# Linear-attention stage: projection and convolution joined into one plan step, and the second gates product moved

**Profile.** One profiled execution on the slowest core, in us unless ns is written; L12 is line 12 of the kernel. 1 busy time (PEld: TensorE's weight loads), 2 busy tenths in 40 slices (PEclk: granted clock), 3 DMA queues, 4 the chain that ended last, 5 costly groups with the idle time before them and its releaser, 6 DMA issues. The chain is left out here.

```text
span 6391.8 us, 88406 instructions
## 1 busy us (share of the span) xinstructions
PE 5689.2 (89%) x33302; PEld 2898.8 (45%) x33302; DVE 3942.1 (62%) x6471; ACT 2809.9 (44%) x4462; POOL 1043.2 (16%) x703
## 2 busy tenths in 40 slices
PE   4999996788959999958999988879999989997999
PEld 1333333444437777742222256653333433334666
DVE  5767774773357777738889722237767777674412
ACT  2656664321113333326777733324444444443333
POOL 0000000220002222211111000003333333242000
PEclk8999997788969999988999989989999999998999
DMA  3211110000021111012111100000000000001000
GB/s 75 44 31 32 32 19 11 0 0 12 0 48 34 28 27 29 16 37 38 31 29 33 16 28 1 1 18 11 11 11 15 11 11 14 8 15 37 4 4 7
DMA packets 119846, 132.59 MB, mean 21 GB/s; under 512 B 44730, under 2 KB 68074, under 8 KB 119098
## 3 DMA queue, kind: packets, MB, share of 16 engines
q1 hardware_dynamic: 119420, 126.95, 9.7%
HBM read 103.47 MB, written 22.07 MB: 20 GB/s over the span
## 5 line engine op out<-in xcount | busy, mean ns | idle before, releaser
L521 DVE TENSOR_REDUCE l_max_parts<-l_p 128x2 f32<-128x1024 f32 x512 | 602.8, 1220 | 219.8 <-PE l_p L497 179.8
L3064 DVE TENSOR_REDUCE wide_max_parts<-wide_p 128x2 f32<-128x1024 f32 x512 | 614.3, 1220 | 161.9 <-PE wide_p L2968 149.4
L667 ACT ACTIVATE attn_w<-l_p 128x512 f32<-128x512 f32 x1024 | 554.1, 596 | 363.8 <-PE l_p L657 275.5
L667 ACT ACTIVATE attn_w<-rot_p 128x512 f32<-128x512 f32 x1024 | 550.5, 597 | 263.1 <-PE rot_p L649 260.8
L521 DVE TENSOR_REDUCE rot_max_parts<-rot_p 128x2 f32<-128x1024 f32 x512 | 601.6, 1218 | 87.4 <-PE rot_p L497 85.2
L2079 PE MATMUL caus_p<-caus_x_one,big 128*128 128x129 f32 x4608 | 640.0, 286 | 13.0 <-ACT big L2139 13.0
L2139 ACT ACTIVATE big<-caus_p 128x512 f32<-128x512 f32 (+3 forms) x768 | 344.9, 489 | 632.8 <-PE caus_p L2065 483.1
L2079 PEld LDWEIGHTS caus_p<-caus_x_one,big 128*128 128x128 f32 x4608 | 590.0, 198 | 50.3 <-ACT big L2139 14.3
L2474 ACT ACTIVATE moe_hidden<-moe_experts,moe_b 128x512 f32<-128x512 f32 x512 | 351.5, 687 | 514.2 <-PE moe_experts L2462 514.2
L2987 PE MATMUL wide_p<-wide_q,wide_k 64*128 64x512 f32 x2048 | 530.7, 597 | 0.0
L3162 ACT ACTIVATE attn_w<-wide_p 128x1024 f32<-128x1024 f32 x342 | 349.6, 1024 | 362.0 <-PE wide_p L2987 360.8
(11 more groups left out here) (513 smaller groups left out, 8240.1 us busy)
## 6 DMA issues: line engine op xcount, KB each, us to landing
wide_inverse<-inverse_rows SPq DMA_DIRECT2D x64, 256.0 KB, 3.9
l_q_stack<-q_parts SPq DMA_DIRECT2D x288, 32.0 KB
l_k_stack<-k_parts SPq DMA_DIRECT2D x288, 32.0 KB
caus_q_stack<-q_parts SPq DMA_DIRECT2D x288, 32.0 KB
caus_k_stack<-k_parts SPq DMA_DIRECT2D x288, 32.0 KB
rot_q_stack<-q_parts SPq DMA_DIRECT2D x288, 32.0 KB
rot_k_stack<-k_parts SPq DMA_DIRECT2D x288, 32.0 KB
big<-in_L_ffn_W SPq DMA_DIRECT2D x32, 256.0 KB, 6.0
```

The lines of the kernel that those rows point to most:

```text
L521: self.nc.vector.tensor_reduce(self.max_parts[:, 2 * p:2 * p + 2, n, half], pair[:, :, 0:self.width(n, half)], AX.X, ALU.max).then_inc(*se ...
L667: self.nc.scalar.activation(self.exps[t % len(self.exps)], bank, ACT.Exp).then_inc(*self.exped.up())
L3064: nc.vector.tensor_reduce(max_parts[:, :, n, h], side, AX.X, ALU.max).then_inc(*maxed.up())
```

**Old kernel.**

| what | us |
|---|---|
| median of 3 runs | 6393.6 (6390.19 to 6401.36) |
| the profiled execution, its own time | 6393.6 |
| its span in the profile | 6391.8 |
| the linear-attention stage in the trace | about 1100 to 1445 |
| VectorE busy from 1155 to 1220 | 58.66 of 65 |
| TensorE busy from 1155 to 1220, at a mean granted clock of 0.79 | 51.92 of 65 |
| TensorE busy from 1100 to 1155, at a mean granted clock of 0.56 | 39.07 of 55 |
| VectorE from the first scan of batch 0 to the end of `more_gates` of part 1 (1157.3 to 1167.7) | 10.4 |
| one ScalarE copy of a projection (128x1024) | 1.01 |

**Task.**

```python
mixed = jnp.einsum('btd,cd->btc', x, W_qkv)
c = conv_general_dilated(mixed.transpose(0, 2, 1), conv_w, padding=[(K - 1, 0)],
                         feature_group_count=CONV_DIM)          # K = 4 taps
mixed = jax.nn.silu(c).transpose(0, 2, 1)
q, k, v = jnp.split(mixed, [d_, 2 * d_], axis=-1)               # then split in heads
z = einsum(x, W_z)
beta = sigmoid(einsum(x, W_b))
g = -jnp.exp(A_log) * jax.nn.softplus(einsum(x, W_a) + dt_bias)
q, k = _l2norm(q) * HD ** (-0.5), _l2norm(k)
def step(S, inp):
    S = S * jnp.exp(g_t)[..., None, None]
    S = S + jnp.einsum('bhd,bhv->bhdv', k_t, v_t * b_t[..., None])
    o_t = jnp.einsum('bhd,bhdv->bhv', q_t, S)
out = out * lax.rsqrt(var + 1e-06) * jax.nn.silu(z)
return jnp.einsum('btd,ed->bte', out, W_out)
```

**Change tried.** A projection was a step of its own in the plan (`mix`), and its convolution (`conv`) another, placed later. Now both carry the name `conv`: at that one place in the list TensorE multiplies, ScalarE copies and VectorE convolves. The lists of the front and of the start are rearranged to match: k_root and silu of q come one place later, gates_turn one place before q_sum; at the start the order of all steps is new, with silu_z, q_sum and then the first pick at its end. The product and first arithmetic of the gates of batches 1 to 3 (`gates`, 1) move from the start to the first step of the recurrence, and the rest of that arithmetic (`more_gates`, 1) from the first step to the third.

```diff
--- before.py
+++ after.py
@@ -1201,10 +1201,9 @@
         return 3 * b + ORDER[g]
 
     def front(b):
-        return [[("mix", b, 1)], [("mix", b, 2), ("conv", b, 1)],
-                [("mix", b, 0), ("conv", b, 2), ("silu", b, 1)],
-                [("k_sum", b), ("conv", b, 0), ("silu", b, 2), ("k_root", b)], [("silu", b, 0)],
-                [("gates_turn", b, 0), ("gates_turn", b, 1), ("q_sum", b)],
+        return [[("conv", b, 1)], [("conv", b, 2), ("silu", b, 1)],
+                [("k_sum", b), ("conv", b, 0), ("silu", b, 2)], [("k_root", b), ("silu", b, 0)],
+                [("gates_turn", b, 0), ("gates_turn", b, 1)], [("q_sum", b)],
                 [("beta", b)], [("decays", b), ("silu_z", b)]]
 
     def tail(b):
@@ -1213,10 +1212,10 @@
                 [("rows", 2 * b), ("rows", 2 * b + 1)], [("stats", b)], [("scale", b)],
                 [("turn", 2 * b), ("turn", 2 * b + 1)]]
 
-    plan = [("mix", 0, 1), ("gates", 0), ("mix", 0, 2), ("conv", 0, 1), ("silu", 0, 1),
-            ("conv", 0, 2), ("more_gates", 0), ("mix", 0, 0), ("k_sum", 0), ("k_root", 0),
-            ("silu", 0, 2), ("gates", 1), ("gates_turn", 0, 0), ("gates_turn", 0, 1), ("conv", 0, 0),
-            ("beta", 0), ("pick", 0, 0), ("decays", 0), ("silu", 0, 0), ("q_sum", 0), ("silu_z", 0)]
+    plan = [("conv", 0, 1), ("gates", 0), ("conv", 0, 2), ("silu", 0, 1), ("k_sum", 0),
+            ("more_gates", 0), ("conv", 0, 0), ("silu", 0, 2), ("k_root", 0), ("gates_turn", 0, 0),
+            ("gates_turn", 0, 1), ("beta", 0), ("decays", 0), ("silu", 0, 0), ("silu_z", 0),
+            ("q_sum", 0), ("pick", 0, 0)]
     behind = [[] for n in range(HD * nb)] + tail(nb - 1)
     for b in range(nb - 1):
         for i, more in enumerate(tail(b)):
@@ -1225,7 +1224,7 @@
     for b in range(1, nb):
         for i, more in enumerate(front(b)):
             ahead[HD * (b - 1) + i] = more
-    ahead[0] = ahead[0] + [("more_gates", 1)]
+    ahead[0], ahead[2] = [("gates", 1)] + ahead[0], ahead[2] + [("more_gates", 1)]
     late = behind[HD * nb:]
     for n in range(HD * nb):
         b, vi = divmod(n, HD)
@@ -1238,7 +1237,7 @@
     plan += [step for piece in late for step in piece]
     plan = with_rings(plan, (1, {"pick": lambda b, vi: (driven, HD * b + vi + 1)}), (1, {
         "gates": lambda part: (g_act, PART[part][1] + 1),
-        "mix": lambda b, g: (mixed_kept, nth(b, g) + 1),
+        "conv": lambda b, g: (mixed_kept, nth(b, g) + 1),
         "silu_z": lambda b: (z_done, b + 1),
         "beta": lambda b: (beta_done, b + 1),
         "decays": lambda b: (decay_done, b + 1),
@@ -1253,7 +1252,7 @@
     bank_of_k, bank_of_sum = ({step[1]: small_banks[:, i, :] for step, i, left in plan if step[0] == kind}
                               for kind in ("k_sum", "o_sum"))
     picked, other = work_banks[:, 0:2, :], work_banks[:, 2:4, :]
-    OTHER = ("gates", "mix", "silu_z", "beta", "decays", "gate")
+    OTHER = ("gates", "conv", "silu_z", "beta", "decays", "gate")
 
     def place_of(kind, i):
         if i is None:
@@ -1333,7 +1332,7 @@
                         t = nc.tensor.transpose(bank[0:2 * H, m * P:(m + 1) * P],
                                                 gates_of(b)[:, 4 * half + m, :], core.ident[:, :])
                     t.then_inc(*gates_turned.up())
-                elif kind == "mix":
+                elif kind == "conv":
                     b, g = args
                     product(w_qkv[:, g * C:(g + 1) * C], xc[:, b * T:(b + 1) * T],
                             pair).then_inc(*conv_mm.up())
```

**Outcome.** New time over old: 1.0067, so slower.

The changed kernel takes 6442.3 us (median of 6 runs, 6433.74 to 6448.89) against 6397.5 us for the kernel before (6 runs, 6390.19 to 6407.45): a ratio of 1.0067, 95% interval 1.0055 to 1.0081, or 44.9 us (0.7%) slower. The profiled execution took 6428.6 us, 5 us less than the fastest of those six, with a span of 6426.8; the span of the one before was 6391.8.

The account below looks back on a forecast made before the run. The linear-attention stage was taken as a 32-step recurrence carried mostly by VectorE, TensorE close behind; 7 (start) + 18 (batch 1) + 20 (batches 2 and 3) = 45 us, nothing after hiding it, gave 6438 us, range 6412 to 6466.

Parts of the forecast that it names:

- the next two batches: Recurrence steps carrying the fronts of batches 2 and 3: +10 us per batch, 20 us together.
- The step in series: Recurrence step with a convolution: drive, pick, projection, copy, convolution in series; VectorE idles about 5 us; grows 2.5, or 4 to 7.
- The fourth step: Fourth step of each batch in the recurrence, now without a convolution: loses about 6 us.
- Batch 1's front: Step 0 gets the gates product VectorE waits for; 10 us of gate arithmetic follows a convolution: +18 us.
- The start: Before the recurrence: decay, silu_z and q sum products, up to 4 us each, now precede the first pick: +7 us.
- The rival: Start 10 us earlier and nine convolutions 2 us faster without new waits, giving about 6370 us; chance of faster 0.06.

**Why the prediction was right.**

**What was forecast and what came.** The prediction was 6438 us, 45 us slower, with a chance of 0.87 for slower; measured were 6442.3 us against 6397.5 before, 44.9 us slower (ratio 1.0067, interval 1.0055 to 1.0081). The sum was +7 us for the start, +18 for batch 0, which carries the front of batch 1, and +20 for the next two batches. The profiled executions showed +4.3, +18.7 and +18.3, together 41.2 us of the stage. The mechanism was right; that the total fits to a tenth of a microsecond is luck, as its terms missed by up to 3 us, and two of them were sized by reasons that held only in part (below).

**The main cause.** With projection and convolution in one step of the list, VectorE waits for a chain that it starts itself: drive, pick of the next step, projection, ScalarE's copy, and only then its convolution. Before, TensorE projected one group while VectorE convolved the one before it. The idle time of VectorE that ended with ScalarE's copy went from 0.3 us to 79.2 us, and its whole idle time in the stage from 95.1 to 149.3 us, while its busy time fell by 13.0 us. Joining only the fronts of batches 1 to 3 in the kernel before made it 27.9 us slower (1.0048). Changing only the position of the projection in the changed kernel, to ahead of the drive instead of behind the pick, brought it to 6389.6 us, no different from the kernel before (0.9990 to 1.0006), and seven of the twelve convolutions, which had waited 47.3 us together, waited for no copy any more. So the position of the projection decides whether the new order costs anything; by that interval the rest of the change, the new start and the moved gates work, costs at most 4 us once this wait is gone.

**The step in series.** The forecast was about 5 us of idle time ahead of each convolution, and a step that is 2.5 us longer, or 4 to 7 us where sums or put products precede the projection, with about 2 us of the wait given back by convolutions that no longer run beside GpSimd. A step of batch 0 (its second) showed a wait of 5.23 us and multiply-adds of 3.92 us instead of 5.89. By the durations in the forecast itself the wait comes to 4.3 us rather than 5 (7.8 us of chain, less drive and scan); the step grew by 3.4 us and not 2.5, since pick and projection took 3.78 and 2.85 us and not 3.2 and 2.4. Second and third step of batch 1 went from 10.05 and 10.40 us to 14.10 and 13.88, those of batch 2 from 10.04 and 10.40 to 15.30 and 17.59. The fourth step, which lost its convolution, went from 11.6 to 6.0 us in both, forecast about 6 less. The first step grew from 11.7 to 17.4 and from 8.5 to 17.6 us. Here the forecast's reason held only in part: it gave the growth of every step with a convolution to the wait behind the pick. But with the projection ahead of the drive this step took 17.4 and 17.3 us too, and VectorE waited about as long for the copy (7.6 and 6.7 us, against 7.6 and 7.0). The line of the changed kernel in batch 1, then that with the projection ahead:

```profile
1256.61 0.76 DVE L1456 TENSOR_SCALAR lin_k_chn<-lin_mixed,lin_taps 128x1024 f32<-128x1024 f32 x1 [7.61 <-ACT lin_mixed L1566]
```

```profile
1238.55 0.75 DVE L1460 TENSOR_SCALAR lin_k_chn<-lin_mixed,lin_taps 128x1024 f32<-128x1024 f32 x1 [7.59 <-ACT lin_mixed L1570]
```

In both, TensorE does the product of silu_z and two put products ahead of that projection. So this growth comes from the first convolution of a front moving one step forward, and the lighter fourth step pays most of it back: with the projection ahead of the drive, batches 1 and 2 were no longer than before (144.8 us against 145.2). In the changed kernel they lost 18.3 us together, forecast 20.

**What the low clock added.** The same third step cost 3.5 us more in batch 1 and 7.2 us more in batch 2. The table of stretches of the changed kernel shows the difference (TensorE, its weight loads, VectorE, ScalarE and GpSimd busy, then the granted clock), and the timeline the products:

```profile
1275.30:1284.60 9.30, 7.99 (x27) 4.55 (x28) 3.74 (x5) 1.44 (x3) 2.35 (x1) 0.82 0.00 0
1355.40:1368.40 13.00, 11.71 (x26) 6.94 (x27) 3.73 (x5) 1.45 (x3) 2.34 (x1) 0.51 0.01 1
```

```profile
1276.61 3.39 PE L1285 MATMUL lin_work<-big,lin_pick_v 128*128 128x512 f32 x4 [5.27 <-DVE lin_drive L1511]
...
1281.54 1.96 PE L1285 MATMUL lin_work<-x_chn,lin_w_qkv 128*128 128x512 f32 x4
...
1356.69 3.78 PE L1285 MATMUL lin_work<-lin_beta_v,lin_pick_v 128*128 128x512 f32 x4 [5.27 <-DVE lin_drive L1511]
...
1363.54 3.76 PE L1285 MATMUL lin_work<-x_chn,lin_w_qkv 128*128 128x512 f32 x4
```

Between 1275.3 and 1284.6 the granted clock was 0.82 and the projection took 1.96 us; between 1355.4 and 1368.4 it was 0.51, the lower level of 1.2 GHz nearly throughout, and the same product took 3.76 us. The chains hold the same products at another clock. In both TensorE had been idle for 5.27 us ahead of the pick. In batch 1 the granted clock was 0.58 during the pick and 1.00 from the sum behind it on; in batch 2 it was 0.50 from the pick to the end of the projection. Here the join cost this step twice as much where the clock stayed low. The Trainium skill, "TensorE: Matmul & The Clock Gate", section "What's actually happening", describes two states of the clock, 1.2 and 2.4 GHz, set by how busy TensorE has been recently; the 1.96 and 3.76 us for one product agree with the two states. Why one chain got the higher level and the other did not is not shown: in the 14 us ahead of the pick TensorE had been busy for 8.7 us in the one and 8.5 us in the other, at a granted clock of 0.87 in both.

**Batch 1's front, where gates work joins.** Forecast +18 us, measured +18.7 in batch 0 (68.7 to 87.3). Its parts, the gates product in step 0 and 10 us of gate arithmetic behind a convolution instead of in a wait, are real: moved by themselves, with projections apart, they lengthened batch 0 by 15.7 us but brought the first drive 9.1 us forward, and the kernel's time did not measurably move (0.9996 to 1.0013). The join of the fronts alone lengthened batch 0 by 7.9 us, so the two do not simply add up (23.6 us, where both together cost 18.7). With the projection ahead of the drive, batch 0 took 71.9 us, 3.2 more than before: the arithmetic still cost its 10 us in full (the third step took 20.4 us against 10.0), but the first step was no longer than before (16.1 us against 15.9) and the fourth gave 5 us back.

**The start.** This was the term sized worst: +7 us forecast, +4.3 measured. The products of decay and silu_z took 3.78 us each at a granted clock of 0.50, as thought, but the q sum (2.23 us) and the pick (1.96 us, not 3.78) ran at 0.83 and 1.00. The forecast gave no working by which three products of up to 4 us, against the 10.45 us that leave the start, come to 7, so that it came within 3 us is luck. With the gates work moved and the old order of the start, the first drive came 9.1 us earlier; with the new order it came 4.3 us later, so the new order cost 13.4 us of the start.

**The rival.** A faster kernel by shorter convolutions and a shorter start did have its mechanism: all twelve convolutions took 3.92 us for their multiply-adds. The three of the start had done so before; of the other nine, five had taken 5.89 us, and four had lost 1.5 to 2.1 us in their first operation. But it buys those 2 us with a wait of 4.9 to 9.4 us ahead of each of the nine, and the start became longer and not 10 us shorter. The Trainium skill, "SBUF — State Buffer", section "SBUF: two separate sides", says that a VectorE operation with two SBUF inputs and a GpSimd operation that reads SBUF exclude each other for a whole instruction. The traces agree: three multiply-adds that started 0.6 us behind the start of a GpSimd product lost 2.0 us (5.89 against 3.92), most of the 2.35 us that this product takes by itself.

**What to carry to other kernels.**

In a plan that all engines follow in the same order, the place of a step is a place on every engine at once. Joining the producer's and the consumer's part under one name takes away the distance at which the producer works ahead, and if a product that waits for the consumer's own last result stands between them, the consumer waits for the whole chain. Put the producer ahead of that product: here this alone took back the whole loss (from a ratio of 1.0067 to the kernel before to one of 0.9998). And work moved out of a start is a gain only if it does not end in the next wait: 9.1 us gained at the first drive were lost again within the first batch of the recurrence, which took 15.7 us more.

**What the runs showed of the hardware.**

A shorter operation need not mean a shorter step: with its multiply-adds beside a GpSimd product (5.89 us) a step took 10.0 us, and with them free of it (3.92 us) 13.4 us, as VectorE waited 5.2 us for the copy of the projection first. The same chain, each time behind a TensorE that had been idle for 5.27 us, took 7.9 us from the start of the pick to the end of the copy in one batch (1276.61 to 1284.55) and 11.7 us in the next (1356.69 to 1368.34), as the granted clock was 0.82 in one and 0.51 in the other.
